# A third W2 buffer, with its load issued before the second product, in a mixture-of-experts stage

**Profile.** The page is one execution under the profiler, slowest core; times in us unless marked ns, Lnnn a source line. Parts: engine busy times, 40 slices in busy tenths (PEclk is TensorE's granted clock), DMA queues, the critical chain, the costliest instruction groups (busy, mean ns, idle before and its releaser), DMA issues.

```text
span 7190.0 us, 66428 instructions; the slowest of 8 cores (7117.6 to 7190.0 us)
## 1 busy us (share of the span) xinstructions
PE 5701.7 (79%) x23458; PEld 2264.2 (31%) x23458; DVE 1544.2 (21%) x2528; ACT 1536.4 (21%) x2067; POOL 150.8 (2%) x177
## 2 busy tenths in 40 slices
PE   2867768688888158788888878888788888878886
PEld 1321222222222123333333333333333333333332
DVE  4332230421111531111211221121111111111124
ACT  0023435124455011121111111211111121112111
POOL 0000000000000000000000000000000000000000
PEclk9977888888888579899989989999899999989998
DMA  4000010200011211221131121211311221122123
GB/s 83 18 24 6 18 36 1 44 15 12 12 24 23 77 30 24 41 30 24 25 43 27 24 41 25 30 24 24 44 27 24 35 37 24 24 41 30 24 30 100
DMA packets 195692, 223.74 MB, mean 31 GB/s; under 512 B 6238, under 2 KB 137758, under 8 KB 195370
## 3 DMA queue, kind: packets, MB, share of 16 engines
q0 software_dynamic: 175824, 151.02, 14.9%
q1 hardware_dynamic: 19546, 68.48, 2.8%
HBM read 345.33 MB, written 25.17 MB: 52 GB/s over the span
## 4 chain that ended last, share of the span: by engine, by line
PE 75%; DMA 10%; DVE 7%; ACT 4%; issue 3%; POOL 0%; DVEq 0%; ACTq 0%; SPq 0%; POOLq 0%
PE pw L934 26%; PE pw L963 12%; DMA T<-L_ffn_exp_W 8%; PE pbO L963 6%; PE pbE L963 6%; PE pbO L615 3%; PE pbE L605 3%; PE pbE L611 3%; PE pw L557 2%; ACT T L584 2%; PE pw L568 2%; PE pw L970 2%; PE pw L650 2%; PE pw L484 2%; PE pw L412 2%
## 5 line engine op out<-in xcount | busy, mean ns | idle before, releaser
L934 PE MATMUL pw<-T 128*128 128x512 bf16 x8192 | 1847.4, 390 | 603.5 <-DMA T<-L_ffn_exp_W 599.4
L947 ACT ACTIVATE T<-pw,T 128x512 bf16<-128x512 f32 x1024 | 703.7, 687 | 3755.9 <-PE pw L934 3755.8
L934 PEld LDWEIGHTS pw<-T 128*128 128x128 bf16 x8192 | 817.5, 100 | 1632.8 <-issue 715.9
L963 PE MATMUL pw<-T 128*128 128x512 bf16 x4096 | 942.4, 381 | 15.2 <-DVE T L980 15.2
L584 ACT ACTIVATE T<-pw 128x1024 bf16<-128x1024 f32 x640 | 655.4, 1024 | 613.4 <-PE pw L557 293.2
L980 DVE SCALAR_TENSOR_TENSOR T<-pbE,T 128x512 f32<-128x512 f32 x256 | 192.2, 751 | 2713.2 <-PE pbE L963 2033.0
L963 PEld LDWEIGHTS pw<-T 128*128 128x128 bf16 x4096 | 390.9, 98 | 570.8 <-issue 121.9
L980 DVE SCALAR_TENSOR_TENSOR T<-pw,T 128x512 f32<-128x512 f32 x512 | 384.5, 751 | 633.7 <-PE pw L963 359.4
L963 PE MATMUL pbE<-T 128*128 128x512 bf16 x2048 | 489.7, 382 | 19.0 <-DVE T L980 19.0
L963 PE MATMUL pbO<-T 128*128 128x512 bf16 x2048 | 487.9, 381 | 0.0
L269 PE MATMUL pw<-T 128*128 128x128 f32 x384 | 93.1, 424 | 431.1 <-DVE T L828 169.3
(11 more groups left out here) (104 smaller groups left out, 2477.3 us busy)
## 6 DMA issues: line engine op xcount, KB each, us to landing
T<-L_ffn_exp_W POOLq DMA_DIRECT2D x32, 2048.0 KB, 16.7
T<-L_ffn_exp_W POOLq DMA_DIRECT2D x128, 512.0 KB, 6.1
T<-xcore SPq DMA_DIRECT2D x32, 512.0 KB, 4.1
T<-x1s SPq DMA_DIRECT2D x32, 512.0 KB, 3.9
x1s<-T SPq DMA_DIRECT2D x16, 512.0 KB, 2.9
atts<-T SPq DMA_DIRECT2D x16, 512.0 KB, 2.7
T<-atts SPq DMA_DIRECT2D x16, 512.0 KB, 4.3
out<-T SPq DMA_DIRECT2D x16, 512.0 KB, 2.7
```

The lines of the kernel that those rows point to most:

```text
L934: tk = kb.em("t", lambda E, sub=sub, ts_=ts_, kc=kc, slw=slw, bank=bank: E.matmul(out=pb[bank][:], lhsT=w1r[slw][:, kc * 256 + sub * 128:k ...
L947: tg = kb.em("s", lambda E, hc=hc, ts_=ts_, e=e, hq=hq, bank=bank: E.activation(out=gmv[:, hc * 2048 + ts_ * 512:hc * 2048 + ts_ * 512 + 512],
L963: tk = kb.em("t", lambda E, tt=tt, ds=ds, hc=hc, bank=bank, idx=idx, hq=hq: E.matmul(out=g4[bank], lhsT=gmv[:, hc * 2048 + tt * 128:hc * 2 ...
```

**Timings so far.**

| | before |
|---|---|
| time, median of 2 runs | 7205.71 us (7190.74 to 7220.67) |
| profiled execution: time / span of the slowest core | 7191.61 us / 7190.0 us |
| PE busy (matmul) | 5701.7 us, 79% |
| DVE busy / ACT busy | 1544.2 us, 21% / 1536.4 us, 21% |
| DMA packets of the software queue, share of 16 engines | 14.9% |
| chain that ended last, by engine | PE 75%, DMA 10%, DVE 7%, ACT 4%, issue 3% |
| mean granted TensorE clock, slowest core | 0.886 |

**Reference program.**

```python
x = x + _layernorm(attn(_layernorm(x)))        # causal, 16 heads, width 1024
x = x + _layernorm(ffn(_layernorm(x)))
# ffn: x1 = x + causal attention(layernorm(x)); x1 + token_moe(layernorm(x1))

def _token_moe(h, gate_W, gate_b, exp_W1, exp_b1, exp_W2, exp_b2):
    logits = flat @ gate_W + gate_b                     # flat: [2048, 1024] per core
    top_v, top_i = jax.lax.top_k(logits, 2)
    w_full = ...                                        # softmax of the two, 0 elsewhere
    for e in range(8):
        mid = jax.nn.gelu(flat @ exp_W1[e] + exp_b1[e]) # W1[e]: [1024, 4096] f32
        y_e = mid @ exp_W2[e] + exp_b2[e]               # W2[e]: [4096, 1024] f32
        out = out + w_full[:, e:e + 1] * y_e
    return out
```

**Patch.**

`w2buf` gets a third buffer, the first 8192 columns of `T6`; before this stage `T6` held the attention's probabilities, its context and the two slots of `att`, so the first load into it waits for their readers. The buffers are taken in turn, `idx % 3`. The load for quarter `idx + 2` is now called between the first and the second product of quarter `idx`; its buffer was read last by quarter `idx - 1`. The biases of an expert (`eb_load`) are loaded one expert ahead.

```diff
--- before.py
+++ after.py
@@ -214,7 +214,7 @@
         r_sscr = [Res(), Res()]
         r_bvb = Res()
         r_bob = Res()
-        r_w2 = [Res(), Res()]
+        r_w2 = [Res(), Res(), Res()]
         r_h2 = Res()
         r_gmh = [Res() for _ in range(16)]
         r_b2r = [Res(), Res()]
@@ -754,20 +754,23 @@
             kb.wt("q", _tok)
         u_toks = [None] * NT
 
-        w2buf = [T2[:, 0:8192], T2[:, 8192:16384]]
+        w2buf = [T2[:, 0:8192], T2[:, 8192:16384], T6[:, 0:8192]]
         h2f = T1
         gmv = T3
         w1r = [T7b[:, 0:2048], T7b[:, 2048:4096]]
 
         def w2_load(idx):
             e, hq = divmod(idx, 4)
-            buf = w2buf[idx % 2]
-            res = r_w2[idx % 2]
+            buf = w2buf[idx % 3]
+            res = r_w2[idx % 3]
             if idx == 0:
                 kb.reuse("g", r_wq)
             if idx == 1:
                 kb.reuse("g", r_qsl)
                 kb.reuse("g", r_whalfA)
+            if idx == 2:
+                for rs in r_pring + r_ctx + [r_att[0], r_att[1]]:
+                    kb.reuse("g", rs)
             src = w2_h[e, hq * 1024:(hq + 1) * 1024, :].rearrange("(hc p) d -> p hc d", p=128)
             return dma("g", buf.rearrange("p (hc d) -> p hc d", d=1024), src, res=res)
 
@@ -911,8 +914,10 @@
         gres4 = [r_pbE, r_pbO, r_pb[4], r_pb[5]]
         for rk in r_kfm:
             kb.reuse("s", rk)
+        eb_load(0)
         for e in range(NE):
-            eb_load(e)
+            if e + 1 < NE:
+                eb_load(e + 1)
             for hq in range(4):
                 idx = e * 4 + hq
                 for hcp in range(4):
@@ -952,7 +957,9 @@
                             kb.used(r_b1p[e % 2], tg)
                             if ts_ == 3:
                                 kb.produce(r_gmh[hc], tg)
-                kb.consume("t", r_w2[idx % 2])
+                if idx + 2 < 32:
+                    w2_load(idx + 2)
+                kb.consume("t", r_w2[idx % 3])
                 for tt in range(NT):
                     for ds in range(2):
                         bank = (tt * 2 + ds) % 4
@@ -963,7 +970,7 @@
                             tk = kb.em("t", lambda E, tt=tt, ds=ds, hc=hc, bank=bank, idx=idx, hq=hq: E.matmul(
                                 out=g4[bank],
                                 lhsT=gmv[:, hc * 2048 + tt * 128:hc * 2048 + tt * 128 + 128],
-                                rhs=w2buf[idx % 2][:, hc * 1024 + ds * 512:hc * 1024 + ds * 512 + 512],
+                                rhs=w2buf[idx % 3][:, hc * 1024 + ds * 512:hc * 1024 + ds * 512 + 512],
                                 start=(hc == 0), stop=(hc == 7 and hq != 0)), inc=(1 if (hc == 7 and hq != 0) else 0))
                         if hq == 0:
                             kb.consume("t", r_b2r[e % 2])
@@ -974,7 +981,7 @@
                             kb.used(r_b2r[e % 2], tk)
                         for hc in range(8):
                             kb.used(r_gmh[hc], tk)
-                        kb.used(r_w2[idx % 2], tk)
+                        kb.used(r_w2[idx % 3], tk)
                         kb.produce(gres4[bank], tk)
                         kb.wt("v", tk)
                         tv = kb.em("v", lambda E, tt=tt, ds=ds, e=e, bank=bank: E.scalar_tensor_tensor(
@@ -986,8 +993,6 @@
                         u_toks[tt] = tv
                         if e == NE - 1 and hq == 3 and ds == 1:
                             emit_final(tt)
-                if idx + 2 < 32:
-                    w2_load(idx + 2)
 
 
         for _tok in out_toks:
```

**Predicted.** The prediction took TensorE to set the time in the mixture of experts. Removing 599 us of waiting for weights and 80 us of slow restart gives 679 us, and 7206 - 679 = 6527 us, range 6485 to 6600 us.

**After the run.** Faster: a run takes 9.2% less time than it did.

The kernel after took 6799.49 us (median of 11 executions, 6517.89 to 7332.45) where the kernel before took 7463.95 us (median of 10, 7183.66 to 7859.43). The ratio is 0.9083, with a 95% interval of 0.8994 to 0.9172: faster, by about 9%.

A forecast was written before the change was run, and what follows sets the result against it.

The forecast's parts named there:

- The cause: Between quarters, first product waits behind GpSimd's W2 load, which waits for its buffer; removing this at 31 joints saves 599.4 us.
- early biases: Expert biases loaded one expert ahead: claimed to add or take nothing, their transfers being ahead already.
- The count of joints: Joints of two quarters in the mixture of experts where the wait and slow restart go away: 31.
- The clock's part: Slow restart of the first product behind each gap, clock at 0.50: 2.6 us per joint, 80 us over 31 joints.
- Sharing with W2: Fourth W1 piece shares queues with W2 but has a quarter of the first product to land; if late, near 6600 us.
- the base of the sum: Time of the kernel before from which the forecast gain of 679 us was subtracted: 7206 us.
- The way to slower: Hardly idle TensorE granted 0.50 for a fifth of mixture-of-experts work: adds 710 us, ends at 7237 us; chance of slower 0.02.

**Why the prediction was right in its main mechanism and wrong in its number.**

**The cause was named rightly.** The prediction said that TensorE stood still at 31 joints of two quarters because GpSimd's W2 load waited for the last matmul of the quarter and the next W1 pieces stood behind it. The main cause of the gain is that this wait is out of W1's way: idle time before the first product fell from 603.5 to 3.1 us, which is 600 of the 672 us between the two profiled executions. With two buffers as before and only W1's first two pieces put ahead of the waiting W2 load, no waiting for weights was left either (6554 to 6569 us); with the early biases on top it was 6510 to 6516 us. So the gain is one of order in a queue, not of room. The third buffer gets the order because the W2 load then waits for a buffer that was given up a quarter earlier; with it, by the program's text, the place of the call does no work of its own, since nothing else on GpSimd stands between the old place and the new; no run moved the call alone.

The count of joints was off by one. In the kernel before TensorE waited for weights 30 times, since at the last joint no W2 load is left to issue. That joint shows the cause a second time, within one execution (the chain of core 7):

```profile
6878.13 18.49 DMA T<-L_ffn_exp_W
6896.62 0.14 issue
6896.76 57.93 PE pw L934 x256
...
7006.49 3.45 PE pw L963 x16
7009.94 55.25 PE pw L934 x256
```

With a W2 load ahead, the first product waited for the transfer and took 57.93 us; with none ahead it followed the second product at once and took 55.25 us.

**The clock's part was sized nearly rightly.** 80 us were forecast for the slow restart, 31 times 2.6 us; the first product's busy time fell by 72.0 us, 30 times 2.4 us. Matmuls that filled the gap of the kernel before kept the clock at 1.00 and took 67.0 us off that busy time, so it was the standing still that cost it. In the kernel before, the weight loads of the first matmuls behind a gap started 0.43 us apart, with the clock at 0.51. The Trainium skill's page "TensorE: Matmul & The Clock Gate", section "Wait — 56ns, not 53.3ns?", gives 426.7 ns from start to start for 512 columns at 1.2 GHz and 215.7 ns at 2.4 GHz; the traces agree, with the 0.43 us above and, in the kernel after, with 55.25 us for 256 matmuls, 216 ns each, at the granted clock 1.00.

**Sharing with W2 was rightly put at nothing.** The prediction charged nothing for the fourth W1 piece, which it had share the queues with the load of W2. It had time to land: 3.1 us of waiting for weights are left in all. (In the kernel after GpSimd issues the fourth piece just ahead of W2; it is the next quarter's first piece that stands behind it.) The DMA order within a queue shows elsewhere: a W1 piece behind W2 landed 18.56 us after its issue, and 5.81 us in a variant that held W1 back until the quarter before was done, so that W2 had gone out long before. The Trainium skill's page "DMA: Bandwidth & Descriptors", section "Two DMAs through the same engine are not ordered", says that descriptors within one queue of one DMA engine start in order, but that an earlier one need not have finished writing when a later one completes. These two numbers agree with the order of the starts.

**Wrong: the early biases "add or take nothing: their transfers were ahead already".** The transfers were, but the step overlooked the waits. The copy of an expert's biases came 9.5 to 10 us behind its transpose, because VectorE's queue passed 128 waits ahead of it. In the kernel before this hid in the gap of 20 us. With the gap gone it would have cost about 30 us: the third buffer alone took 6547 to 6552 us. With those 128 waits made one, it took 6515 to 6517 us. So the change needed its second part to get the last 30 of its 672 us. The sum came out near the truth because it charged nothing for this delay, and the change happened to move the biases an expert ahead, out of its reach: that was luck.

**Wrong: the base of the sum, and so the range.** The prediction took 679 us from 7206 us, the median of two executions of the kernel before, and gave 6485 to 6600 us. The median of ten was 7463.95 us, and that of the kernel after 6799.49 us, outside the range. The difference of the medians is 664.5 us, against 679 us forecast; the profiled execution took 6519.24 us, against 6527 us; and the ratio is 0.9083, where 6527 / 7206 is 0.906. What failed is the step from two close executions to a narrow range for the median of many, while these spread over more than 600 us. The spread goes with lower granted clocks, in both kernels; what sets them stays open.

**The way to slower: not in the profiled execution, and no sign of it from the change.** The prediction's rival was a busy TensorE that is granted the 0.50 level for a fifth of its work. In the profiled execution TensorE at full work for over 3 ms was granted 1.00 throughout that stretch. A lower clock under full work does exist: in an execution with the third buffer alone (6630.23 us), core 3 had this window (length, then PE, PEld, DVE, ACT and POOL busy, the granted clock, DMA share, GB/s), with no transfers and TensorE busy all the time, and it was as busy, at the same 0.81, in all windows from 6400 to 6500 us:

```profile
6400.00:6405.00 5.00, 5.00 (x20) 2.07 (x19) 1.93 (x3) 0.00 (x0) 0.00 (x0) 0.81 0.00 0
```

The level there is 0.81, not 0.50. Nothing lays it to the change: the median of the kernel after lies 281.6 us above its lowest time, that of the kernel before 280.3 us.

**What to carry to other kernels.**

In an in-order queue that issues loads, look for a load that must wait for its buffer and stands ahead of one that is needed sooner; putting the sooner one first, or giving the waiting one a spare buffer, takes away the whole wait, and the order alone may do. Count a second price for each pause of TensorE, here 2.2 to 2.6 us of restart on average for pauses from under 4 to 20 us. When a large gap goes, go through what had been hiding in it, such as a small copy behind a long row of waits already met, and wait only for the last of many events of one engine.

**What the runs showed of the hardware.**

- A pause as short as 6.5 us (W1 held back) led to the 0.50 clock when the work went on. So did one of under 4 us (0.50 in the window of 2 us behind it); pauses of up to 3.8 us at six places went with 13.3 us of slower matmuls, 2.2 us each.
- A row of 128 waits that are all met still took VectorE's queue 9.5 to 10 us, about 76 ns each, and the profile shows it only as "issue".
- The transfers of a joint did not lower the clock: it stayed at 1.00 with 215 GB/s coming in while matmuls filled the gap.
- A TensorE busy all the time ran at a granted clock of 0.81 for 100 us on end in one execution, in windows without any transfer too; that lies between the 0.50 and the 1.00 of the other windows.
- The same 2048 KB and 512 KB loads held a joint for 20.8 us while the cores loaded together and for 16.6 us on a core that had drifted ahead of most of them; that the sharing is the cause is not shown.
